# Routed stages: first choices routed in five groups between the norm's chunks, slots cleared in larger packets

### What does this kernel compute?

```python
logits = xt @ wg                                  # 4096 tokens x 8 experts
gates_k, idx_k = top_k(softmax(logits), 2)
m = one_hot(idx_k).transpose(1, 0, 2).reshape(K * T, E)   # all first choices, then all second ones
loc = sum((cumsum(m, axis=0) - 1) * m, axis=-1)   # place of a token in its expert
valid = loc < cap
disp = zeros((E, cap, D)).at[idx_k, min(loc, cap - 1)].add(xt * valid)
h = relu(disp @ w1 + b1);  out = h @ w2 + b2
y = sum(gates_k * valid * out[idx_k, loc])
x = x + 0.5 * y
```

### What does the change do?

First choices are routed in five groups of chunks (0; 1-2; 3-4; 5-6; 7) inside the loop of the norm; each group's tiles are stored as soon as its slots are known. The counts of earlier groups are kept in `carry`, and one scan over all experts, with zeros at the segment starts (`segs`), takes the place of eight. Second choices are routed in one piece behind the loop. Group logits use two PSUM banks in turn. The clears of the first stage's two tables use packets of eight rows, from a larger blank tile; the clear of the slots is issued behind two of the four token loads. In the second stage GpSimd no longer waits for all engines before it stores. In the layout, `segs` takes 352 words where `ones64` took 64, and two gaps of 336 words in the attention's layout go.

```diff
+ROUTES = ((0, 1), (1, 3), (3, 5), (5, 7), (7, 8))
+R = len(ROUTES) + 1
+CHOOSE, LOCATE = {2: 0, 4: 1, 6: 2}, {3: 0, 5: 1, 7: 2}
...
-        ones64 = sb("ones64", [P, K * TILES])
+        segs = sb("segs", [P, 44 * E])
...
+        carry = cut([E])
+        blank = yg[:, :, :, :].rearrange("p a b d -> p (a b d)")[:, 0:8 * ROW]
...
-        cut.at += 336
         vb = cut([NB, TIME])
-        cut.at += 336
...
+            def clear_wide(t, name):
+                n = 8 * t.shape[1]
+                sp_.dma_start(t.rearrange("(p a c) d -> p a (c d)", p=P, c=8),
+                              blank[:, 0:n].unsqueeze(1).to_broadcast([P, SLOTS // P // 8, n])).then_inc(sem(name), 16)
+            tokens_in(0)
+            tokens_in(1)
             for dst, src in loads[0]:
                 sp_.dma_start(dst, src).then_inc(sem("consts0"), 16)
+            sp_.wait_ge(sem("prepared"), ZEROED)
+            clear_wide(disp[0], "disp_zero")
+            tokens_in(2)
+            tokens_in(3)
...
-                    clear(ytok[0], "ytok_zero")
+                    clear_wide(ytok[0], "ytok_zero")
...
             def experts(m, k):                       # GpSimd
                 pool.wait_ge(sem("disp_zero"), 16 * (m + 1))
-                pool.wait_ge(sem("ln_keep"), CHUNKS * (m + 1))
-                for q in range(K):
-                    hold(pool, sem("slots"), K * m + q + 1)
-                    for t in range(TILES):
+                for q, r, c0, c1 in [(0, r, *ROUTES[r]) for r in range(R - 1)] + [(1, R - 1, 0, CHUNKS)]:
+                    hold(pool, sem("slots"), R * m + r + 1)
+                    hold(pool, sem("ln_keep"), CHUNKS * m + c1)
+                    for t in range(PER_CHUNK * c0, PER_CHUNK * c1):
                         if q and t % PUT == 0:
                             hold(pool, sem("second"), TILES // PUT * m + t // PUT + 1)
...
-            stage_end(pool, 2)
+            pool.drain().then_inc(sem("stage"), 1)
             experts(1, 2)
...
+            def choose(m, r, q=0):                   # VectorE
+                c0, c1 = ROUTES[r] if q == 0 else (0, CHUNKS)
+                ts = slice(PER_CHUNK * c0, PER_CHUNK * c1)
+                n = PER_CHUNK * (c1 - c0)
+                if q == 0:
+                    dve.wait_ge(sem("logits"), (R - 1) * m + r + 1)
+                src = bank_of(r, q)[:, ts, :]
+                revb = rev[:, :].unsqueeze(1).to_broadcast([P, n, E])
+                mq = mask[:, q, :].rearrange("p (t e) -> p t e", e=E)[:, ts, :]
+                chain(dve.tensor_reduce(g1[q][:, ts], src, AX, ALU.max))
+                chain(dve.tensor_tensor(g8[0][:, ts, :], src, over(g1[q][:, ts], E), ALU.is_equal))
+                chain(dve.tensor_tensor(g8[1][:, ts, :], g8[0][:, ts, :], revb, ALU.mult))
+                chain(dve.tensor_reduce(rank[:, q, ts], g8[1][:, ts, :], AX, ALU.max))
+                dve.tensor_tensor(mq, g8[1][:, ts, :], over(rank[:, q, ts], E), ALU.is_equal).then_inc(sem("masks"), 1)
+                dve.wait_ge(sem("masks"), R * m + r + 1)
+                if q == 0:
+                    chain(dve.scalar_tensor_tensor(g8[2][:, ts, :], mq, LOWEST, src, ALU.mult, ALU.add))
+            def locate(m, r, q=0):
...
+                dve.wait_ge(sem("counts"), R * m + r + 1)
...
+                chain(dve.tensor_tensor_scan(incl[:, 0:n * E], segments(n), pbank(5)[:, TILES * E:TILES * E + n * E], 0.0,
+                                             ALU.mult, ALU.add))
+                chain(dve.tensor_tensor(here, incl[:, 0:n * E].rearrange("p (e t) -> p t e", t=n),
+                                        pbank(5)[:, 0:n * E].rearrange("p (t e) -> p t e", e=E), ALU.add))
+                if r:
+                    chain(dve.tensor_tensor(here, here, carry.unsqueeze(1).to_broadcast([P, n, E]), ALU.add))
+                    chain(dve.tensor_tensor(carry, carry, by_e[:, :, n - 1], ALU.add))
+                else:
+                    chain(dve.tensor_copy(carry, by_e[:, :, n - 1]))
+                chain(dve.tensor_tensor(here, here, mq, ALU.mult))
...
+                dve.tensor_tensor(put_at[:, TILES * q + PER_CHUNK * c0:TILES * q + PER_CHUNK * c1], slot[:, q, ts], far[:, q, ts],
+                                  ALU.add).then_inc(sem("slots"), 1)
+            def route_rest(m):
+                for r in (3, 4):
+                    choose(m, r)
+                    locate(m, r)
+                choose(m, R - 1, 1)
+                locate(m, R - 1, 1)
             for c in range(CHUNKS):                  # first stage
...
                 ln_statistics(0, c)
...
+                if c in LOCATE:
+                    locate(0, LOCATE[c])
                 if c:
                     ln_apply(0, c - 1, (c - 1) % 2)
+                if c in CHOOSE:
+                    choose(0, CHOOSE[c])
             ln_apply(0, CHUNKS - 1, 1)
+            route_rest(0)
...
                 ln_statistics(2, c)                  # second stage, in the same way
+                if c in LOCATE:
+                    locate(1, LOCATE[c])
                 if c:
                     ln_apply(2, c - 1, (c - 1) % 2)
+                if c in CHOOSE:
+                    choose(1, CHOOSE[c])
             ln_apply(2, CHUNKS - 1, 1)
+            route_rest(1)
...
+            def count(m, r, q=0):                    # TensorE
+                c0, c1 = ROUTES[r] if q == 0 else (0, CHUNKS)
+                at = slice(PER_CHUNK * c0 * E, PER_CHUNK * c1 * E)
+                n = PER_CHUNK * (c1 - c0) * E
+                pe.wait_ge(sem("masks"), R * m + r + 1)
+                if r:
+                    pe.wait_ge(sem("slots"), R * m + r)
+                pe.matmul(pbank(5)[:, 0:n], tri[:, :], mask[:, q, at], start=True, stop=True)
+                pe.matmul(pbank(5)[:, TILES * E:TILES * E + n], onesb[:, :], mask[:, q, at].rearrange("p (t e) -> p e t", e=E),
+                          start=True, stop=True).then_inc(sem("counts"), 1)
+            def stream(m, turn, ahead=None):
+                for c in range(CHUNKS):
+                    if ahead:
+                        ahead(c)
+                    turn(c)
+                    if c + 1 in CHOOSE:
+                        count(m, CHOOSE[c + 1])
+                    if c == CHUNKS - 1:
+                        count(m, 3)
+                    gates(m, c)
+                count(m, 4)
+                count(m, R - 1, 1)
```

More of the change, by code:

```diff
@@ L333, in build, with segments @@
         ZEROED, BIAS_SPLIT, U_PADDED = 1, 2, 3
+        def segments(n):
+            at = {4: 0, 8: 4 * E, TILES: 12 * E}[n]
+            return segs[:, at:at + n * E]
         def unit(g):
@@ L343, in _, with tokens_in @@
         def _(sp_):
-            for b in range(BATCH):
+            def tokens_in(b):
                 sp_.dma_start(X[:, PER_BATCH * b:PER_BATCH * (b + 1), :],
                               a["L0_attn_x"][b].rearrange("(j p) d -> p j d", p=P)).then_inc(sem(f"row_in{b}"), 16)
+            def clear_wide(t, name):
[4 more added lines that the diff above has]
+            tokens_in(1)
             for dst, src in loads[0]:
                 sp_.dma_start(dst, src).then_inc(sem("consts0"), 16)
+            sp_.wait_ge(sem("prepared"), ZEROED)
+            clear_wide(disp[0], "disp_zero")
+            tokens_in(2)
+            tokens_in(3)
             def clear(t, name):
@@ L354, in clear @@
                               zero[:, 0:width].unsqueeze(1).to_broadcast([P, SLOTS // P, width])).then_inc(sem(name), 16)
-            sp_.wait_ge(sem("prepared"), ZEROED)
-            clear(disp[0], "disp_zero")
             for dst, src in loads[1]:
@@ L469, in _ @@
             pool.memset(mean_w[:, :], 1.0 / P).then_inc(sem("ones"), 1)
-            pool.memset(ones64[:, :], 1.0).then_inc(sem("ones"), 1)
+            pool.memset(segs[:, :], 1.0).then_inc(sem("ones"), 1)
+            pool.wait_ge(sem("ones"), 3)
+            for n in (PER_CHUNK, 2 * PER_CHUNK, TILES):
+                pool.memset(segments(n).rearrange("p (e t) -> p e t", t=n)[:, :, 0:1], 0.0).then_inc(sem("ones"), 1)
             pool.memset(eps[:, :], EPS).then_inc(sem("ones"), 1)
@@ L1022, in _ @@
             chain = Chain(dve, "dve_chain")
-            dve.memset(zero[:, :], 0.0).then_inc(sem("prepared"), 1)
+            dve.memset(zero[:, :], 0.0)
+            dve.memset(blank, 0.0).then_inc(sem("prepared"), 1)
             chain(dve.memset(XT[:, :, 0:CONV_PAD], 0.0))
@@ L1057, in ln_apply, with bank_of @@
                 ins.then_inc(sem("ln_x"), 1)
+            incl, loc, _ = run
+            place, base, slot, far = (g64[j].rearrange("p (a b) -> p a b", b=TILES) for j in (0, 3, 4, 5))
+            def bank_of(r, q):
+                return pbank((7, 4)[r % 2])[:, 0:TILES * E].rearrange("p (t e) -> p t e", e=E) if q == 0 else g8[2]
+            def choose(m, r, q=0):
[15 more added lines that the diff above has]
+                    chain(dve.scalar_tensor_tensor(g8[2][:, ts, :], mq, LOWEST, src, ALU.mult, ALU.add))
```

(63 more changed lines are left out.)

### What does the profiler show before the change?

One profiled execution on the slowest core, in us unless ns is written; L12 is line 12 of the kernel. 1 busy time (PEld: TensorE's weight loads), 2 busy tenths in 40 slices (PEclk: granted clock), 3 DMA queues, 4 the chain that ended last, 5 costly groups with the idle time before them and its releaser, 6 DMA issues.

```text
span 2385.1 us, 23154 instructions
## 1 busy us (share of the span) xinstructions
PE 1940.8 (81%) x6362; PEld 954.4 (40%) x6384; DVE 1611.6 (68%) x2079; ACT 1034.4 (43%) x1548; POOL 1250.4 (52%) x772
## 2 busy tenths in 40 slices
PE   3079676888888704977999899997876999989998
PEld 3047531333333502764444444443333444444443
DVE  6023476999999721328999856664785999946554
ACT  3222186555555331215555454442434555553332
POOL 1735202999999264543999700000974999900000
PEclk9999895999999956989999999998888999999999
DMA  9323292555554121334000000001531100000000
GB/s 163 119 78 106 91 145 72 176 174 173 174 174 171 35 62 50 106 116 102 1 0 0 0 1 1 0 0 50 171 106 53 36 0 0 0 1 5 9 9 13
DMA packets 122928, 163.41 MB, mean 69 GB/s; under 512 B 11378, under 2 KB 90557, under 8 KB 122726
## 3 DMA queue, kind: packets, MB, share of 16 engines
q1 hardware_dynamic: 114662, 146.23, 22.7%
q0 software_dynamic: 8192, 16.30, 2.0%
HBM read 124.89 MB, written 38.15 MB: 68 GB/s over the span
## 4 chain that ended last, share of the span: by engine, by line
PE 50%; issue 17%; POOL 15%; DVE 10%; DMA 3%; ACT 3%; POOLq 0%; SPq 0%; DVEq 0%; ACTq 0%
PE ps L1825 9%; PE ps L1798 9%; PE ps L1554 5%; POOL arena L535 5%; PE ps L1754 5%; PE ps L1564 4%; PE ps L1744 4%; PE ps L1680 3%; POOL slot_inputs L481 2%; PE ps L1799 2%; POOL arena L514 2%; DMA slot_inputs<-zero 2%; POOL arena L571 2%; POOL arena L577 1%; DVE arena L1275 1%
## 5 line engine op out<-in xcount | busy, mean ns | idle before, releaser
L543 POOL TENSOR_TENSOR arena<-arena 128x1024 f32<-128x1024 f32 x128 | 244.9, 1914 | 78.1 <-DVE arena L1322 71.8
L1744 PE MATMUL ps<-c_phiT,arena 128*128 128x512 f32 x512 | 265.8, 601 | 8.7 <-ACT arena L784 5.3
L1798 PE MATMUL ps<-XT,c_phiT 128*128 (+1 forms) x512 | 261.8, 593 | 0.9
L1754 PE MATMUL ps<-arena 128*128 128x512 f32 x512 | 241.2, 594 | 5.7 <-POOL arena L535 5.7
L535 POOL TENSOR_TENSOR arena<-arena 128x1024 f32<-128x1024 f32 x128 | 244.8, 1914 | 0.0
L509 POOL TENSOR_TENSOR arena<-XT,arena 128x1024 f32<-128x1024 f32 x86 | 171.9, 2041 | 138.9 <-DMA arena<-input_gates 138.9
L571 POOL TENSOR_TENSOR arena<-arena 128x1024 f32<-128x1024 f32 x32 | 74.7, 2351 | 309.6 <-DMA arena<-value_rows 309.6
L1825 PE MATMUL ps<-arena 128*128 128x512 f32 x512 | 227.4, 603 | 11.1 <-DVE arena L1388 11.1
L798 ACT ACTIVATE arena<-ps 128x1024 f32<-128x1024 f32 x128 | 131.2, 1025 | 213.1 <-PE ps L1745 213.1
L1388 DVE TENSOR_TENSOR arena<-arena 128x4096 f32<-128x4096 f32 x32 | 140.2, 4422 | 120.5 <-ACT arena L864 120.5
L857 ACT ACTIVATE arena<-ps,c_phi_bc 128x512 f32<-128x512 f32 x256 | 174.8, 687 | 90.8 <-PE ps L1799 82.8
(11 more groups left out here) (225 smaller groups left out, 3554.7 us busy)
## 6 DMA issues: line engine op xcount, KB each, us to landing
arena<-input_gates SPq DMA_DIRECT2D x128, 512.0 KB, 4.1
arena<-value_rows SPq DMA_DIRECT2D x32, 512.0 KB, 4.8
slot_inputs<-zero SPq DMA_DIRECT2D x2, 4128.0 KB, 38.3
arena<-slot_inputs SPq DMA_DIRECT2D x32, 258.0 KB, 2.9
arena<-in_L_ffn_w SPq DMA_DIRECT2D x32, 256.0 KB, 3.7
token_outputs<-zero SPq DMA_DIRECT2D x2, 4096.0 KB, 34.8
arena<-token_outputs SPq DMA_DIRECT2D x16, 512.0 KB, 7.4
X<-in_L_attn_x SPq DMA_DIRECT2D x4, 512.0 KB, 6.1
```

The source lines that it names most:

```text
L543: pool.tensor_tensor(Ed[:, r, :].rearrange("p (n q) -> p n q", q=PSLOT), Lc[:, r, :].rearrange("p (n q) -> p n q", q=PSLOT), over(mD[:, r, ...
L1744: pe.matmul(pbank(2 * h + c), xts[:, r // 2, :], phiT[:, at:at + CHUNK], start=True, stop=False)
L1754: ins = pe.matmul(pbank(4 + 2 * h + c), xns[:, r // 2, :], Dd[:, r, CHUNK * c:CHUNK * (c + 1)], start=start, stop=stop, skip_group_check=True)
L1798: pe.matmul(pbank(t % 4), phiT[:, P * t:P * (t + 1)], xt(b, c), start=True, stop=False)
```

### How long did it take before?

| | |
|---|---|
| median of three runs | 2386.73 us (2385.13 to 2390.76) |
| the profiled execution's own time | 2386.93 us |
| its span | 2385.1 us |
| TensorE busy | 1940.8 us (81%) |
| VectorE busy | 1611.6 us (68%) |
| GpSimd busy | 1250.4 us (52%) |
| ScalarE busy | 1034.4 us (43%) |
| mean granted TensorE clock | 0.939 |

### What was expected?

GpSimd's 64 serial stores, 1.27 us each, were taken to set the end of both routed stages, and the change to move their start. Gains of 20 and 19 us gave 2387 − 39 = 2348 us, range 2330 to 2365.

### Did it help?

The kernel now needs 1.8% less time.

The changed kernel takes 2345.54 us (median; 2344.53 to 2345.87) beside 2387.2 us of the kernel before: a ratio of 0.9823, 95% interval 0.9806 to 0.984, so 41.7 us faster. The profiled execution took 2345.74 us, its span is 2343.9 us where it was 2385.1. One slow execution of about 4254 us of the kernel before, and one of it with the new clear alone, are counted in the medians of the experiments (2386.17 and 2385.96 us) and left out of the ratios.

What follows compares the result with a forecast made beforehand.

Steps and rivals of the forecast that it cites:

- the stores wait for the clear, 20 us: First routed stage: stores wait for the 39.4 us clear; with wide packets they start near 21 us; gain 20 us.
- The clear's price: First stage's wide clear: 4.2 MB need about 13 us at about 320 GB/s; issued at about 6 us, landing near 21.
- group three at 43 us, then 52 stores unbroken to 109 us: First stage: third token load comes behind the clear, VectorE has group three at 43 us, 52 stores then take 66 us.
- The end before, 129.2 us: First stage, kernel before: last store's end at 129.2 us, 81.3 us after the clear's landing at 47.9 us.
- groups two and three at 827 and 839, end at 905, gain 19: Second routed stage: first group goes at about 816 us, 52 stores after group three end at 905 instead of 924 us.
- The sum: Whole kernel: the two stages' gains of 20 and 19 us add up, 2387 − 39 = 2348 us.
- The experts only move earlier: Experts behind the stores in both routed stages: they only start earlier, with no further gain or loss counted.
- The way to the other side, later operations slowed by moved tiles: VectorE's or GpSimd's later operations: a few per cent longer, giving back over 39 us, about 2400 us; chance of slower 0.05.

### Why was the prediction right, and which terms were off?

**The main cause: GpSimd's 64 stores of 1.28 us set the end of each routed stage, and they start earlier.** The forecast of 2348 us missed by 2.5 us, within its range of 2330 to 2365; the mechanism was right, and that the total came so close is in part luck (see the sum). The stores are as long as before (0.97 us and 0.30 us between them); the last one starts 23.8 us earlier in the first stage, and the second stage adds 20.9 us. That it is the early start, and not the new routing as such, is shown: with GpSimd's wait for all engines put back ahead of the second stage's stores, and the grouped routing kept, the kernel took 2380.25 us and that stage's last store came 34.8 us later. About 7 us of these come from the wait's new place behind the second choices' routing; without them too the stage would be 8 us longer than before the change.

**First stage, "the stores wait for the clear, 20 us".** The prediction had the clear as what the stores wait for, and 20 us to gain. True, but half the story. The wide clear alone, behind two of the four token loads and with the old routing, left the time where it was (2385.96 us beside 2386.17): the clear lands near 19 us, yet the stores start at 46.7 us, because routing all 32 tiles at once comes last. The early routing alone took 2365.96 us, and its first stage ended 1.6 us earlier, with the clear landing late as ever. Singly the halves give this stage about 2 us each; together 23.8. In the kernel before the second limit, the routing, lay 8 us below the first: the first choices had their slots at 40.0 us and the clear landed at 47.9. The new clear itself took most of this room, as it made the third token load late: VectorE waited 5.5 us for it and had the slots at 45.6 us.

**The clear's price.** The prediction scaled the bandwidth of later slices to full engines: 13 us of transfer from an issue at 6 us, and a landing near 21 us, 2 us later than the two add up to. It took 13.5 us from issue to landing, was issued at 5.0 us and landed near 18.5. The same 4128 KB in packets of 516 bytes took 39.4 us before: 107 GB/s against 313. With all four token loads ahead of the clear in both kernels it is 37.9 us in single rows against 13.4, so the order of the loads is not the reason. But nor is it shown to be the number of packets. The clear of the other table, the token outputs, has rows of exactly 512 bytes. In the kernel before, in single rows too, it took 21.3 us in the first stage, 197 GB/s (KB and us from issue to landing):

```profile
token_outputs<-zero SPq DMA_DIRECT2D x1, 4096.0 KB, 21.3
```

In packets of eight rows it took 15.7 to 19.4 us from kernel to kernel. The Trainium skill ("DMA: Bandwidth & Descriptors", Specifications) gives 512 bytes as the least transfer for line rate. The rows of 516 bytes of this trace don't agree, at a third of the rate of packets of 4128; those of 512 bytes come near it, with 197 GB/s beside 216 to 267 in packets of eight rows. Why the rows of 516 bytes are so slow was not tried.

**The groups, "group three at 43 us, then 52 stores unbroken to 109 us".** The prediction had group three late, behind the third token load. This step was off. Group three was ready at 39.0 us, before GpSimd was through with group two, so the run without a real stall is 60 stores from 29.4 us and ends at 106.8 us. The reason given was off as well: in the changed kernel the third token load, behind the clear, holds the norm up by 0.81 us only, as VectorE routes the first group meanwhile. What paces the second group is VectorE's norm and routing from the constants on: with four token loads ahead of the constants, VectorE waited 2.8 us for them and the stage ended 3.1 us later; with the constants moved up again and the clear left behind all four loads, the first store came at 23.5 in place of 19.4 us and the last one at 105.97 in place of 105.78. So in the changed kernel the order of the loads matters through the constants, not through the clear. The last run is a single execution (2345.63 us).

**The end before, 129.2 us.** The prediction took this as the end of the last store. It was read off the chain, which shows the last store as its DMA; its last store as GpSimd's work is the 63rd. The 64th started at 129.53 and ended at 130.5 us. Of the 3.8 us by which the first stage beat its 20, 1.3 are this, 2.3 the groups, and the rest is rounding.

**Second stage, "groups two and three at 827 and 839, end at 905, gain 19".** The prediction set the stage by the arrival of these groups. Right: on the scale of the kernel before, 21.3 us later than the new one, groups two and three came at 825.9 and 836.8 us and the stores ended at 903.1. That the first four stores count though a stall follows them is shown too: with them held until the second group was routed, the first stage ended 4.9 us later and the kernel took 2351.9 us, 6.4 us more.

**The sum.** 23.75 + 20.87 is 44.6, but the span fell by 41.2: 2.5 us were lost between the first stage's last store and the second stage, and 0.9 behind the second. Of the first loss 1.2 us is one piece: the experts' first eight matmuls took 6.61 us where they took 5.42. The rest was not followed. "The experts only move earlier" was so a little too kind. The first stage gave 3.8 us more than forecast and the second 1.9; the 3.4 us lost behind them made up for more than half of that. Taken singly the terms are off by up to a fifth; their sum is close because these errors have opposite signs.

**The way to the other side, later operations slowed by moved tiles.** The prediction saw 2400 us there. The traces show none. Three of GpSimd's large multiplying groups, with means of 1914, 2041 and 2351 ns before, are after as below, the second of them even 2.5% shorter. VectorE's two largest groups went from 2275 to 2274 ns and stayed at 1213.

```profile
L565 POOL TENSOR_TENSOR arena<-arena 128x1024 f32<-128x1024 f32 x128 | 244.7, 1912 | 78.0 <-DVE arena L1382 72.4
...
L531 POOL TENSOR_TENSOR arena<-XT,arena 128x1024 f32<-128x1024 f32 x86 | 169.6, 1990 | 140.2 <-DMA arena<-input_gates 140.2
L593 POOL TENSOR_TENSOR arena<-arena 128x1024 f32<-128x1024 f32 x32 | 74.5, 2342 | 310.0 <-DVE arena L1487 310.0
```

### What carries over to other kernels?

Where a long serial issue ends a stage, count its items, find its last stall and price what is left from there; every item that goes ahead of that stall is saved, even when the engine idles afterwards. A wait that ends last hides the one behind it: read when the second releaser was ready before you credit the removal of the first, since here each half of the change alone gave that stage 2 us and both together 24. Read too whether the change itself delays the second releaser, as the wide clear did by making a token load late. And where a row has a size like the 516 bytes here, clear in packets of several rows: 13.4 us in place of 37.9, where rows of 512 bytes had 2 to 6 us to gain.

### What did the runs show that was not expected?

The clear in rows of 516 bytes also holds the queue that issues it. SyncE's next issue behind it took 28 us in the kernel before:

```profile
9.27 27.96 SPq L359 DMA_DIRECT2D c_b<-in_h_b  x1
```

Behind the wide clear the next two issues, the token loads, took 10 us together:

```profile
5.70 9.96 SPq L353 DMA_DIRECT2D X<-in_L_attn_x  x2
```

With all four token loads ahead of the wide clear, the issue that took 28 us takes 0.65:

```profile
9.29 0.65 SPq L376 DMA_DIRECT2D c_b<-in_h_b  x1
```

In the first stage the experts' first eight matmuls after TensorE's idle time took between 5.1 and 6.6 us from kernel to kernel (the next eight 3.70 us), with a granted clock of 1.00, the upper of its two levels, over the 12 us around them both before and after. What sets them within that range was not tried.
